# Clustering block on one core: norm guard on another engine, other places in the step for the table, merged rank and one-hot operations

**Profile.** One profiled execution on the slowest core, in us unless ns is written; L12 is line 12 of the kernel. 1 busy time (PEld: TensorE's weight loads), 2 busy tenths in 40 slices (PEclk: granted clock), 3 DMA queues, 4 the chain that ended last, 5 costly groups with the idle time before them and its releaser, 6 DMA issues.

```text
span 4552.0 us, 131916 instructions
## 1 busy us (share of the span) xinstructions
PE 4150.9 (91%) x45648; PEld 3907.1 (86%) x45648; DVE 3975.9 (87%) x8406; ACT 2714.6 (60%) x8331; POOL 3103.7 (68%) x3525
## 2 busy tenths in 40 slices
PE   2788999999999999999999999999999999999982
PEld 1788889998899988899999898999888999989981
DVE  5887899998999989998999989999899988888872
ACT  5655566666666666666666666666666665555542
POOL 2455666677777777777777767777777777777762
PEclk9999999999999999999999999999999999999996
DMA  5554455587888978989999878888789986667668
GB/s 186 126 126 118 122 129 138 148 199 176 194 199 197 192 182 192 197 195 191 191 195 197 197 180 192 200 200 199 176 191 200 196 182 156 163 156 165 157 154 266
DMA packets 1865906, 810.31 MB, mean 178 GB/s; under 512 B 1670288, under 2 KB 1670688, under 8 KB 1865248
## 3 DMA queue, kind: packets, MB, share of 16 engines
q1 hardware_dynamic: 1865248, 801.86, 76.5%
HBM read 398.82 MB, written 260.05 MB: 145 GB/s over the span
## 4 chain that ended last, share of the span: by engine, by line
PE 67%; issue 7%; POOL 7%; DVE 6%; POOLq 4%; SPq 3%; DMA 3%; ACT 3%; ACTq 0%; DVEq 0%
PE bank L1187 47%; PE bank L1319 7%; PE bank L1365 5%; PE bank L1334 3%; PE bank L1355 2%; POOL vals L727 2%; DVE norm L1147 2%; POOLq L622 2%; POOL vals L784 1%; DVE rnorm L1150 1%; POOL dl L723 1%; DMA chunk<-x 1%; DMA out<-fin 1%; SPq L414 1%; POOL tab L624 1%
## 5 line engine op out<-in xcount | busy, mean ns | idle before, releaser
L723 POOL TENSOR_TENSOR dl<-dsq,dh 128x512 fp32r<-128x512 f32 x503 | 649.5, 1291 | 694.0 <-ACT dh L897 694.0
L983 ACT ACTIVATE lnn<-rnorm 128x16 f32<-128x16 f32 x512 | 110.8, 216 | 1466.8 <-DVE rnorm L1150 1466.8
L774 POOL TENSOR_TENSOR xl<-xr,xh 128x512 fp32r<-128x512 f32 x512 | 656.2, 1282 | 359.0 <-ACT xh L936 348.0
L1076 DVE TENSOR_REDUCE rank<-bank 128x8 f32<-128x512 f32 x1024 | 654.0, 677 | 15.4 <-PE bank L1187 14.8
L1090 DVE TENSOR_TENSOR hot<-bank,rank 128x512 bf16<-128x512 f32 x1024 | 656.4, 683 | 1.3 <-issue 1.3
L1187 PE MATMUL bank<-xh,wph 128*128 128x256 f32 x2048 | 587.5, 287 | 54.0 <-DVE rnorm L1150 38.7
L1187 PE MATMUL bank<-ch,yh 128*128 128x256 f32 x2048 | 629.2, 307 | 0.0
L1187 PE MATMUL bank<-wph,xh 128*128 128x256 f32 x2048 | 605.2, 295 | 6.0 <-ACT mvx L904 4.9
L784 POOL TENSOR_TENSOR vals<-vals 128x528 f32<-128x528 f32 x512 | 547.5, 1069 | 58.6 <-PE bank L1334 21.3
L1187 PE MATMUL bank<-cl,yh 128*128 128x256 f32 x2048 | 580.6, 283 | 0.0
L1187 PE MATMUL bank<-ch,yl 128*128 128x256 f32 x2048 | 579.7, 283 | 0.0
(11 more groups left out here) (203 smaller groups left out, 12758.2 us busy)
## 6 DMA issues: line engine op xcount, KB each, us to landing
xr<-x SPq DMA_DIRECT2D x1024, 128.0 KB, 2.6
mixed<-xr SPq DMA_DIRECT2D x480, 256.0 KB, 2.8
chunk<-x SPq DMA_DIRECT2D x448, 256.0 KB, 4.1
fin<-mixed SPq DMA_DIRECT2D x448, 256.0 KB, 3.9
out<-fin SPq DMA_DIRECT2D x896, 128.0 KB, 3.2
xr<-x SPq DMA_DIRECT2D x64, 256.0 KB, 6.6
hot_t<-hot SPq DMA_TRANSPOSE x1024, 3.1
out<-hot_t SPq DMA_DIRECT2D x18, 512.0 KB, 5.8
```

The lines of the kernel that those rows point to most:

```text
L723: pool.tensor_tensor(d_low[:, :, :], d_all[:, :, :], d_high[:, :, :].bitcast(F32), ALU.subtract).then_inc(s_dl, 1)
L774: pool.tensor_tensor(xl[:, G0 % 2], xr[:, G0 % SLOTS], xh[:, G0 % 2].bitcast(F32), ALU.subtract).then_inc(s_xl, 1)
L1076: op = V.tensor_reduce(rank[:, t], sims[t], axis=AX.X, op=ALU.max)
```

**Timings so far.**

- time, median of 3 runs: 4547.81 us (4546.17 to 4555.53)
- the profiled execution: 4553.8 us, its span 4552.0 us
- mean granted TensorE clock: 0.981
- TensorE matmuls (PE): 4150.9 us busy, 91%
- TensorE weight loads (PEld): 3907.1 us, 86%
- VectorE (DVE): 3975.9 us, 87%
- ScalarE (ACT): 2714.6 us, 60%
- GpSimd (POOL): 3103.7 us, 68%

**Task.**

```python
y = einsum('nchw,dc->ndhw', gn(x), Wp) + bp          # 512 channels: 8 heads x (32 point + 32 value)
# per head and 64x64 region: xf = pixels (4096), cf = the 64 block means (centres)
nx = x_point / maximum(norm(x_point), 1e-12)
nc = c_point / maximum(norm(c_point), 1e-12)
sim = sigmoid(alpha * nx @ nc.T + beta)              # 4096 x 64
max_v, max_i = sim.max(axis=2), sim.argmax(axis=2)   # best centre of every pixel
agg = cat_c.at[idx].add(mv[:, None] * cat_x)         # sums of the weighted values per centre, and of the weights
agg = agg[:, :-1] / agg[:, -1:]
disp = mv[:, None] * agg[idx]                        # every pixel gets its centre's value back
x = x + einsum('nchw,dc->ndhw', disp, Wm) + bm
```

**Change tried.**

- The lower bound on the norms (`rnorm`, one 128x16 operation per step) moves from VectorE to the end of GpSimd's step. The next projection on TensorE waits for the sum of the squares (`s_n2s`), no longer for the bounded value; ScalarE's logarithm waits for GpSimd.
- VectorE's maximum over the centres and its comparison with the maximum are one operation each over two adjacent PSUM banks, where they were one per tile; the semaphore of the one-hots is one, not two.
- GpSimd's `table_rest` stands at the head of its step, ahead of `dl` and the second remainder; ScalarE's `hold_totals` stands ahead of the exponentials and of `yh` and `ysq`.
- The two matmuls with zeros that opened and closed the accumulation of a region are gone; the first and last real matmuls carry the flags.

```diff
+        bank0, both = ps("bank0", 512), ps("similarities", TILES * HS)
+        bank = [bank0, both[:, 0:HS], both[:, HS:2 * HS]] + [ps(f"bank{b}", 512) for b in range(3, 8)]
...
 @block.gpsimd
             for i in range(STEPS):
+                R = (i - 20) // GROUPS
+                if (i - 20) % GROUPS == 0 and 0 <= R < 4 * N:
+                    table_rest(R)
                 if on(JD):
                     pool.wait_ge(s_dh, upto(JD))
...
                     pool.tensor_tensor(vals[:, REST2], vals[:, REST1], vtop[:, REST1],
                                        ALU.subtract).then_inc(s_v3, 1)
-                R = (i - 20) // GROUPS
-                if (i - 20) % GROUPS == 0 and 0 <= R < 4 * N:
-                    table_rest(R)
...
+                if on(G1):
+                    pool.wait_ge(s_n2s, upto(G1))
+                    pool.tensor_scalar(rnorm[:, :], norm2[:, :], NORM2_MIN, None, ALU.max).then_inc(s_nc, 1)
 @block.scalar
+                R = (i - 19) // GROUPS
+                if (i - 19) % GROUPS == 0 and 0 <= R < 4 * N:
+                    hold_totals(R)
                 for n, c in units_at(i - 1):
                     square_chunk(n, c)
...
-                R = (i - 19) // GROUPS
-                if (i - 19) % GROUPS == 0 and 0 <= R < 4 * N:
-                    hold_totals(R)
 @block.vector
-                    sims = [s_ps[t][:, :].rearrange("p (h s) -> p h s", h=HEADS) for t in range(TILES)]
-                    for t in range(TILES):
-                        dve.wait_ge(s_sim[t], upto(G2))
-                        op = V.tensor_reduce(rank[:, t], sims[t], axis=AX.X, op=ALU.max)
-                    op.then_inc(s_rk, 1)
+                    sims = both[:, :].rearrange("p (a s) -> p a s", s=CENTRES)
+                    dve.wait_ge(s_sim[TILES - 1], upto(G2))
+                    V.tensor_reduce(rank[:, :, :].rearrange("p t h -> p (t h)"), sims, axis=AX.X,
+                                    op=ALU.max).then_inc(s_rk, 1)
...
-                    for t in range(TILES):
-                        V.tensor_tensor(hot[:, G2 % 2, t].rearrange("p (h s) -> p h s", h=HEADS), sims[t],
-                                        rank[:, t].rearrange("p (h o) -> p h o", o=1).broadcast_to(
-                                            [P, HEADS, CENTRES]), ALU.is_equal).then_inc(s_hot[t], 1)
+                    V.tensor_tensor(hot[:, G2 % 2].rearrange("p t (h s) -> p (t h) s", h=HEADS), sims,
+                                    rank[:, :, :].rearrange("p t (h o) -> p (t h) o", o=1).broadcast_to(
+                                        [P, TILES * HEADS, CENTRES]), ALU.is_equal).then_inc(s_hot, 1)
...
                     dve.wait_ge(s_n2, upto(G1))
+                    dve.wait_ge(s_nc, upto(G1 - 1))
                     V.tensor_reduce(norm2[:, :], n_ps[:, :].rearrange("p (a c) -> p a c", c=CH), axis=AX.X,
                                     op=ALU.add).then_inc(s_n2s, 1)
-                    dve.wait_ge(s_n2s, upto(G1))
-                    V.tensor_scalar(rnorm[:, :], norm2[:, :], NORM2_MIN, None, ALU.max).then_inc(s_nc, 1)
 @block.tensor
-                    pe.wait_ge(s_nc, upto(G1 - 1))
+                    pe.wait_ge(s_n2s, upto(G1 - 1))
...
-                        mm(a_ps, zero[:, 0], zero[:, :, 0:AGG].broadcast_to([P, KT, AGG]), start=True, stop=False,
-                           skip_group_check=True)
...
-                                        start=False, stop=False, skip_group_check=True)
-                    if G3 % GROUPS == GROUPS - 1:
-                        op = mm(a_ps, zero[:, 0], zero[:, :, 0:AGG].broadcast_to([P, KT, AGG]), start=False,
-                                stop=True, skip_group_check=True)
+                                        start=first and t == 0 and kt == 0, stop=last and t == TILES - 1,
+                                        skip_group_check=True)
```

More of the change, by code:

```diff
@@ L137, in cluster_block @@
         ez = sb("ez", [P, 2, TILES * HEADS])
-        zero = sb("zero", [P, 1, P], BF16)
         mvp = sb("mvp", [P, 2, P], BF16)
@@ L203, in cluster_block, with ps @@
         offset = [small[:, 62 + 4 * b:64 + 4 * b] for b in range(2)]
-        bank = [ctx.enter_context(nc.psum_tensor(f"bank{i}", [P, 512], F32)) for i in range(8)]
+        def ps(name, columns):
+            return ctx.enter_context(nc.psum_tensor(name, [P, columns], F32))
+        bank0, both = ps("bank0", 512), ps("similarities", TILES * HS)
+        bank = [bank0, both[:, 0:HS], both[:, HS:2 * HS]] + [ps(f"bank{b}", 512) for b in range(3, 8)]
         y_ps = bank[0][:, :].rearrange("p (m f) -> p m f", m=M)
@@ L231, in cluster_block @@
         s_rk = sem("ranked")
-        s_hot = sems("one_hot", TILES)
+        s_hot = sem("one_hot")
         s_v = sem("values")
@@ L412, in transpose_hot @@
                 for t in range(TILES):
-                    sp.wait_ge(s_hot[t], upto(G))
+                    sp.wait_ge(s_hot, upto(G))
                     sp.dma_start_transpose(hot_t[:, G % HOTS, :, t * P:(t + 1) * P], hot[:, G % 2, t]
@@ L715, in _ @@
             for i in range(STEPS):
-                G0, G2, G3, JD = i, i - 2, i - 3, i - GATHER - 1
+                G0, G1, G2, G3, JD = i, i - 1, i - 2, i - 3, i - GATHER - 1
+                R = (i - 20) // GROUPS
+                if (i - 20) % GROUPS == 0 and 0 <= R < 4 * N:
+                    table_rest(R)
                 if on(JD):
@@ L1011, in _ @@
             V.memset(tab[:, :, :, :, :, :], 0.0)
-            V.memset(zero[:, :, :], 0.0)
             V.memset(ones[:, :], 1.0)
@@ L1080, in _ @@
                     dve.wait_ge(s_rn, upto(G2))
-                    if (i - 20) % GROUPS == 0 and i >= 20:
-                        dve.wait_ge(s_tread, upto((i - 20) // GROUPS))
+                    if (i - 19) % GROUPS == 0 and i >= 19:
+                        dve.wait_ge(s_tread, upto((i - 19) // GROUPS))
                     V.tensor_tensor(zarg[:, G2 % 2], rank[:, :, :].rearrange("p t h -> p (t h)"), r_ps[G2 % 2],
@@ L1267, in _ @@
                         px = slice(t * P, (t + 1) * P)
-                        pe.wait_ge(s_hot[t], upto(G2 - 1))
+                        pe.wait_ge(s_hot, upto(G2 - 1))
                         for m in range(M):
@@ L1310, in _ @@
                     if J1 == late + 1:
-                        pe.wait_ge(s_hot[0], upto(NG - 1))
+                        pe.wait_ge(s_hot, upto(NG - 1))
                     g_bank = weighted_set(J1)[4]
@@ L1326, in _ @@
                         pe.wait_ge(s_tread, upto(G3 // GROUPS - 1))
-                        mm(a_ps, zero[:, 0], zero[:, :, 0:AGG].broadcast_to([P, KT, AGG]), start=True, stop=False,
-                           skip_group_check=True)
                     pe.wait_ge(s_v3, upto(G3))
+                    first, last = G3 % GROUPS == 0, G3 % GROUPS == GROUPS - 1
                     for t in range(TILES):
@@ L1347, in _ @@
                     if JX == late + 1:
-                        pe.wait_ge(s_hot[1], upto(NG - 1))
+                        pe.wait_ge(s_hot, upto(NG - 1))
                     x_bank = weighted_set(JX)[5]
```

**Estimate beforehand.** TensorE was taken to be within a tenth of bounding the kernel, 4150.9 of 4552.0 us busy. Gains of 28 (guard), 38 (table), 11 (zeros) and 10 us (joined operations) sum to 87, so 4461 us, between 4400 and 4515.

**After the run.** Run time went up by 1.0%.

The changed kernel takes 4596.23 us (median of 4 runs, 4591.77 to 4598.03) against 4548.22 us before: a ratio of 1.0101, 95% interval 1.0084 to 1.0119, so it is 1% slower, where 2% faster was forecast. The span of the profiled execution is 4590.1 us at a mean granted clock of 0.983 (0.981 before): the clock is no part of it.

The account below looks back on a forecast made before the run.

Parts of the forecast that it names:

- Off VectorE, TensorE goes on after the sum; 28 of 40 us: Projection's wait for the guarded norm: moving the guard to GpSimd gains 28 of 40 us, ScalarE's logarithm coming later.
- the lateness behind GpSimd: ScalarE's logarithm, and with it dh, dl and the mixing, come 0.1 to 0.25 us later behind GpSimd (estimate).
- The guard waits in GpSimd's order behind late remainders: Strongest way to slower: ScalarE, dl and the mixing slip 0.2 us in most steps, 4575 us; chance of slower 0.08.
- 1.2 of the 2.8 us per region, 38 us: Waits for table and similarities' spread: earlier copy and table gain 1.2 of 2.8 us per region, about 38 us.
- The feared delay of `dl`: On GpSimd, the table's rest now delays dl, for which the mixing will wait; so only 1.2 of 2.8 us counted.
- 10 and 11 us: Joined ranks and one-hots on VectorE gain 10 us, mostly hidden behind TensorE; removed zeros gain 11, half of 22 hidden.

**Why the change is slower, and where the prediction failed.**

The prediction added four gains to 87 us: 28 for the guard of the norms off VectorE, 38 for the earlier table, 11 for the zeros and 10 for the joined operations. The kernel became 48 us slower.

**The main cause is the guard on GpSimd: it comes later there, and the value matmuls wait for it by way of ScalarE.** Moved alone it made the kernel 2.9% slower (ratio 1.0286, about 130 us); put back alone on VectorE in the changed kernel it left 4501.2 us, 1.2% faster than before, against 4596.23 with it on GpSimd (by the ratios to the kernel before, measured anew beside these runs, 2.2% or about 101 us). The rest of the change is a gain of about 55 us, and the guard more than eats it. The 59 us forecast for the rest are near this in sum, though not part by part. TensorE's idle time ahead of the weight loads of the value matmuls went from 59.5 to 227.2 us over the whole run, and was 59.1 us again with the guard put back.

**"Off VectorE, TensorE goes on after the sum; 28 of 40 us."** This step failed, and in sign. The prediction looked at one who waits for the guard, the projection, whose wait was shown. The other is ScalarE: logarithm, exponential, `dh`, then `mvx`, which frees the bank for the value matmuls, TensorE's next work after the projection. In the kernel before, these matmuls already waited for `mvx`: at the median of the plain steps (no table, no new centres) they started 0.14 us after its end and 0.25 us after the last matmul of the projection, where matmuls in a row follow at 0.11 to 0.12 us. As each matmul is booked with 0.28 us, hardly any of this showed as a wait for `mvx`: 2.9 us in 3400. The prediction followed `dh` to `dl` and the mixing and passed by `mvx`. It had put the lateness behind GpSimd at 0.1 to 0.25 us and that was right (guard's end after the sum: 0.21 us before, 0.34 after, median of all 512 steps), though the prediction gave no row for it; with no slack it went into the time, 7.77 to 7.89 us per plain step. Nor could a plain step gain: there the projection follows the similarities, which cover the guard (in one such step of the kernel before, the guard ended at 2502.63 us of the trace and the projection started at 2502.95).

**"The guard waits in GpSimd's order behind late remainders"** was the prediction's way to the slower side, with 4575 us, and it comes near. It is not a slip in most steps, as said there, and its path is `mvx` and not `dl` and the mixing. In the trace after, the guard starts more than 0.3 us after the sum in 153 of 512 steps, 179 us in all, each time behind the first value remainder. These steps hold most of the loss: added up step by step, the changed kernel is 96 us longer than with the guard put back, 70 of them in these 153 steps; with the guard alone moved it is 135 us, 105 of them in 156 such steps. On VectorE its stretches, the excess over 0.17 us, made 93 us in the kernel before. The move thus did not take a stall away: 142 of the 153 steps are ones in which VectorE's guard had been held beside GpSimd's work, and there the guard now waits in GpSimd's queue instead.

**The link by way of `mvx` is shown by breaking it.** With the guard left on GpSimd and the logarithm put behind `dh` and `mvx`, the kernel took 4417.05 us (ratio 0.9697), 179 us less than the changed kernel, the plain step was 7.64 us, and no idle time was left ahead of the weight loads of the value matmuls. That is more than the guard's place costs, in part because logarithm and exponential left the loop too. Which place is the better one depends on ScalarE's order: with the logarithm behind the copy and the guard back on VectorE the kernel took 4646.61 us (ratio 1.0206). There GpSimd, mostly with `dl`, held the guard, which took 0.88 us on average, and the projection waited 163.6 us for it in 3400.

**The table, "1.2 of the 2.8 us per region, 38 us".** Mechanism right, size too small beside the moved guard: with the table's parts put back the kernel took 4682.59 us, so there they are worth about 80 us (ratios to the kernel before: 1.0278 and 1.0101). With the guard on VectorE the table, the joined operations and the zeros together gained 55 us; what the table alone is worth there was not measured. The gather's wait for the table fell from 45.1 to 5.7 us over the whole run. The feared delay of `dl` is there, 18.5 us in 3400 (44.6 with the guard put back), and smaller than the gain.

**Joined operations and zeros, "10 and 11 us".** Together with the zeros' removal they changed nothing that can be measured (1.0278 with them against 1.0286 without, guard on GpSimd in both). The busy time fell, as the pages show, before and after:

```profile
L1076 DVE TENSOR_REDUCE rank<-bank 128x8 f32<-128x512 f32 x1024 | 654.0, 677 | 15.4 <-PE bank L1187 14.8
L1090 DVE TENSOR_TENSOR hot<-bank,rank 128x512 bf16<-128x512 f32 x1024 | 656.4, 683 | 1.3 <-issue 1.3
```

```profile
L1080 DVE TENSOR_REDUCE rank<-similarities 128x16 f32<-128x1024 f32 x512 | 625.8, 1222 | 103.5 <-PE similarities L1189 87.6
...
L1093 DVE TENSOR_TENSOR hot<-similarities,rank 128x1024 bf16<-128x1024 f32 x512 | 624.3, 1219 | 1.1 <-DMA hot_t<-hot 0.6
```

That is 60 us less work (1310.4 to 1250.1), and 88 us more idle time ahead of it, which ends with TensorE's similarities. VectorE was not what the step waited for. The Trainium skill, Perfetto Trace Analysis, section Optimizing Scalar/DVE Operations, says that grouping can improve throughput if the engine is saturated. Here VectorE was 87% busy before, and the grouping gave less busy time and no shorter kernel, which does not speak against the page.

**What stays open.** The moved guard costs 130 us alone and 101 us beside the earlier table; most of the difference lies in the steps with a late guard (105 against 70 us), and why these cost less beside the earlier table was not followed. The joined operations and the zeros were not tried apart, nor with the guard on VectorE. The logarithm behind the copy was not tried on the kernel before.

**What to carry to other kernels.**

Before moving a short operation, list all that wait for it, directly and through in-order engines, and measure each one's slack on the timeline, from the end of the last producer to the start of the consumer. A short wait of TensorE can show as no idle time and still set the step; compare the distance of its starts with that of matmuls in a row (here 0.25 us against 0.11 to 0.12). An operation between two engines is priced by when its result is ready, queue and hop included, and not by its own duration. Where it is slow only because another engine is busy just then, moving it to that engine trades a stall for a queue; taking it off the loop, with the logarithm and the exponential, gained about 4% of the changed kernel here (4596.23 to 4417.05 us).

**What the runs showed of the hardware.**

VectorE's guard, fp32 from SBUF to SBUF, 128x16, does not end while a GpSimd operation that began before it still runs. In the kernel before, a step after a table shows it (timeline):

```profile
2419.65 1.29 POOL L774 TENSOR_TENSOR xl<-xr,xh 128x512 fp32r<-128x512 f32 x1
2420.88 1.11 DVE L1150 TENSOR_SCALAR rnorm<-norm 128x16 f32<-128x16 f32 x1
2420.90 1.07 POOL L784 TENSOR_TENSOR vals<-vals 128x528 f32<-128x528 f32 x1
```

The guard starts 0.06 us ahead of the end of one GpSimd operation (2420.94) and is held through the next: it ends at 2421.99, that operation at 2421.97. In the kernel before, 192 guards started inside a GpSimd operation, and none ended ahead of it. Of its 512 guards 153 took over 0.3 us, and each of these ended within 0.1 us of the end of a GpSimd operation, at the median 0.03 us after it; with the guard on VectorE and the logarithm behind the copy 413 took over 0.3 us, 356 of them ending with `dl`. The profile books the stall as duration of the guard and not as idle time, so a mean of 354 ns beside 170 ns was the only sign. VectorE's sums, which read PSUM, are not held: they took 677 to 693 ns in the kernel before, though 491 of 512 ran over 0.2 us beside a GpSimd operation. The Trainium skill, SBUF — State Buffer, section "SBUF: two separate sides", states an exclusive lock on a port pair that VectorE, in some of its operations, shares with GpSimd, held for a whole instruction. Ends 0.03 us after GpSimd's agree with that; that the guard is one of these operations is what the trace adds. As 0.03 us is less than the 0.17 us of a free guard, part of its work runs before it is let go; which part is not shown.
